# A two-layer perceiver on one core: order of the work at the entry of layer 1, and the norm and idle stretches of the last feed-forward

## The diff under test

At the entry of layer 1 all 28 matmuls of the first chunk move ahead of the turning of the queries and of the own projection; its squares, values and normalisation move forward on ScalarE and VectorE too. The own keys, scores, softmax and values move to later points, and the own softmax is issued in two parts. In the last feed-forward the two norms of the input become one, with the variance scaled by 1 + 1e-5 and 1e-10 added; one of three rounding instructions of the input goes, and one of two for the hidden values, without the clips that can't act. ScalarE norms tile 1 of the hidden values. Transposes whose output nothing reads are put in at three places on TensorE.

```diff
+def keep_running(nc, c, place, count):
+    for _ in range(count):
+        nc.tensor.transpose(place, c["ident"][:], c["ident"][:])
...
 # cross-attention of layer 1, TensorE
                 project_queries(q)
+            keys_values(0, 0, 28)
+            turn_queries()
             project_own()
-            turn_queries()
...
+                if n == 3:
+                    own_values()
                 if 0 <= n - 1 < N:
                     turn_keys(n - 1)
-                if n == 3:
-                    own_values()
...
-                    if n < N:
+                    if 0 < n < N:
                         keys_values(n, (0, 5, 10, 15, 20, 24)[i - 2], (5, 10, 15, 20, 24, 28)[i - 2])
-                    if n == 1 and i == 3:
+                    if n == 1 and i == 2:
+                        turn_own_keys()
+                    if n == 1 and i == 4:
                         own_scores()
-                if n == 0:
-                    turn_own_keys()
-                if n == 2:
-                    turn_own_probs()
+                    if n == 2 and i == 5:
+                        turn_own_probs()
...
 # ScalarE
             entry_rstds(1)
+            squares_of_keys(0)
+            copy_values(0)
             queries_high(1)
+            keys_rstd(0)
             queries_high(0)
...
-                if n == 3:
-                    copy_own_probs()
...
                 if n == 1:
+                    own_keys()
                     own_exps()
-                if n < N:
+                if n == 2:
+                    copy_own_probs()
+                if 0 < n < N:
                     squares_of_keys(n)
                     copy_values(n)
                     keys_rstd(n)
-                    if n == 0:
-                        own_keys()
...
 # VectorE
             heads_normed(1, ps[:, SCORE + 1, :], 1, q_normed)
+            variances(0)
             queries_full(0)
             queries_full(1)
+            keys_normed(0)
             queries_low()
...
                 if n == 1:
-                    own_softmax()
-                if n < N:
+                    own_keys_masked()
+                    own_softmax(0)
+                if 0 < n < N:
                     variances(n)
...
-                if n < N:
+                if 0 < n < N:
                     keys_normed(n)
-                if n == 0:
-                    own_keys_masked()
+                if n == 1:
+                    own_softmax(1)
...
 # self-attention of layer 1, TensorE, last slot
+                    if s == NS - 1:
+                        pe.wait_ge(t_copied, 2 * s)
+                        keep_running(nc, c, t_ps[:, 0, 0:P], 32)
                     turn(s)
...
 # last feed-forward, ScalarE
+                if n < QT:
+                    nc.scalar.activation(logvar[:, q], mv[:, q, 1], ACT.Ln, bias=eps_twice[:],
+                                         scale=1.0 + 1e-5).then_inc(log_done, 1)
...
+            act.wait_ge(shift_made, 1)
+            for half in range(2):
+                cols = slice(half * HALF, (half + 1) * HALF)
+                nc.scalar.activation(h[:, 1, cols], h[:, 1, cols], ACT.Identity, scale=rstd[:, 1:2],
+                                     bias=shift[:]).then_inc(h_normed, 1)
...
 # TensorE
             pe.wait_ge(h_ready, 8)
+            keep_running(nc, c, y_ps[:, 0, 0:P], 20)
+            pe.wait_ge(moments_done, 2 * QT)
+            keep_running(nc, c, y_ps[:, 0, 0:P], 30)
+            pe.wait_ge(rounded, 1)
...
 # VectorE
-                for n, source in enumerate((x, xn)):
-                    statistics(source[:, q, :], q, 0)
-                    moments(q, 1)
-                    normalise(source[:, q, :], xn[:, q, :], q, 2 * q + n)
+                statistics(x[:, q, :], q, 0)
+                moments(q, 1)
+                normalise(x[:, q, :], xn[:, q, :], q, q)
...
-                then_wait(nc.vector.tensor_scalar(src, src, ROUND, 127.0, ALU.subtract, ALU.min))
-                nc.vector.tensor_scalar(inq[:, q, :], src, -128.0, None, ALU.max).then_inc(in_ready, 1)
+                nc.vector.tensor_scalar(inq[:, q, :], src, ROUND, 127.0, ALU.subtract, ALU.min).then_inc(in_ready, 1)
...
-                normalise(h[:, q, :], h[:, q, :], q, 2 * QT + q)
+                if q == 0:
+                    normalise(h[:, 0, :], h[:, 0, :], 0, QT)
+                    dve.wait_ge(moments_done, 2 * QT)
+                    dve.wait_ge(rstd_done, 2 * QT)
+                    nc.vector.tensor_scalar(shift[:], mv[:, 1, 0:1], rstd[:, 1:2], -1.0, ALU.mult,
+                                            ALU.mult).then_inc(shift_made, 1)
+                else:
+                    dve.wait_ge(h_normed, 2)
...
-                    then_wait(nc.vector.tensor_scalar(src, src, inv_step[:], 127.0, ALU.mult, ALU.min))
-                    nc.vector.tensor_scalar(src, src, -128.0, ROUND, ALU.max, ALU.add).then_inc(rounded, 1)
+                    nc.vector.tensor_scalar(src, src, inv_step[:], ROUND, ALU.mult, ALU.add).then_inc(rounded, 1)
```

More of the change, by code:

```diff
@@ L1925, in own_keys_masked, with own_softmax @@
                                         .to_broadcast([P, NG, HG * DCA]), ALU.mult).then_inc(own_k_masked, 1)
-            def own_softmax():
+            def own_softmax(part):
                 as_groups = lambda t: t.rearrange("p (g w) -> p g w", w=DCA)
                 wide = best.unsqueeze(2).to_broadcast([P, QT * H, DCA])
[L1930 to L1933, removed]
+                if part == 0:
+                    dve.wait_ge(own_scored, 1)
+                    then_wait(nc.vector.tensor_reduce(best, as_groups(ps[:, OUT + 1, :]), AX_X, ALU.max))
+                    nc.vector.tensor_tensor(as_groups(own_probs), as_groups(ps[:, OUT + 1, :]), wide, ALU.subtract)\
+                      .then_inc(own_shifted, 1)
+                    return
                 dve.wait_ge(own_exped, 1)
@@ L2538, in feed_forward_1 @@
         peak, step, inv_step = t.sb("peak", [P, 1]), t.sb("step", [P, 1]), t.sb("inv_step", [P, 1])
-        scale, back = t.sb("scale", [P, 2, QT]), t.sb("back", [P, 1])
+        scale, back, eps_twice = t.sb("scale", [P, 2, QT]), t.sb("back", [P, 1]), t.sb("eps_twice", [P, 1])
+        shift = t.sb("shift", [P, 1])
+        shift_made, h_normed = t.sem("shift_made"), t.sem("h_normed")
         chain, moments_done, log_done, rstd_done = map(t.sem, ("chain", "moments_done", "log_done", "rstd_done"))
@@ L2559, in _ @@
             nc.gpsimd.memset(back[:], -ROUND).then_inc(back_made, 1)
+            nc.gpsimd.memset(eps_twice[:], 1e-10).then_inc(back_made, 1)
         @block.scalar
@@ L2563, in token_rstd @@
             def token_rstd(n):
-                q = slice(n // 2 % QT, n // 2 % QT + 1) if n < 2 * QT else slice(n % QT, n % QT + 1)
+                q = slice(n % QT, n % QT + 1)
                 act.wait_ge(moments_done, n + 1)
-                nc.scalar.activation(logvar[:, q], mv[:, q, 1], ACT.Ln, bias=c["eps5"][:]).then_inc(log_done, 1)
+                if n < QT:
+                    nc.scalar.activation(logvar[:, q], mv[:, q, 1], ACT.Ln, bias=eps_twice[:],
+                                         scale=1.0 + 1e-5).then_inc(log_done, 1)
+                else:
+                    nc.scalar.activation(logvar[:, q], mv[:, q, 1], ACT.Ln, bias=c["eps5"][:]).then_inc(log_done, 1)
                 act.wait_ge(log_done, n + 1)
                 nc.scalar.activation(rstd[:, q], logvar[:, q], ACT.Exp, scale=-0.5).then_inc(rstd_done, 1)
+            act.wait_ge(back_made, 2)
             for q in range(QT):
-                token_rstd(2 * q)
-                token_rstd(2 * q + 1)
+                token_rstd(q)
                 act.wait_ge(in_turned, q + 1)
@@ L2581, in _ @@
             for q in range(QT):
-                token_rstd(2 * QT + q)
-            act.wait_ge(back_made, 1)
+                token_rstd(QT + q)
+            act.wait_ge(shift_made, 1)
[3 more added lines that the diff above has]
+                                     bias=shift[:]).then_inc(h_normed, 1)
             for q in range(QT):
```

## The computation

```python
# layer 1, cross-attention: the last 16 context rows ("own" keys and values, DCA) have weights
# and a softmax of their own; the other 4080 rows are the main keys
y_dca, y_main = y[:, -DCA:, :], y[:, :-DCA, :]
kv_dca = (y_dca @ Wkv_dca + bkv_dca).reshape(b, DCA, 2, H, HD)
k_dca, v_dca = _ln(kv_dca[:, :, 0], kn_dca_w, kn_dca_b), kv_dca[:, :, 1]
q = _ln((x @ Wq + bq).reshape(b, s1, H, HD), qn_w, qn_b)
kv = concatenate([y_main @ Wk + bk, y_main @ Wv + bv]).reshape(b, s2, H, 2 * HD)
k, v = _ln(kv[..., :HD], kn_w, kn_b), kv[..., HD:]
ctx = _attn(qT, kT, vT) + _attn(qT, k_dcaT, v_dcaT)          # then @ Wo + bo

# layer 1, feed-forward: the caller norms x, and _bitlinear norms it once more
def _bitlinear(x, w, b):
    xn = _layer_norm(x)                      # eps 1e-5
    xq = _activation_quant(xn)               # 127 / max|x|, round, clip to -128..127
    return einsum(xq, _weight_quant(w)) + b
h = gelu(_bitlinear(_layernorm(x), w1, b1))  # 512 -> 2048
x = x + _bitlinear(h, w2, b2)                # 2048 -> 512
```

## Baseline

| | |
|---|---|
| time, median of 3 runs | 1817.29 us (1815.18 to 1819.25) |
| the profiled execution | 1820.15 us, span in the trace 1818.4 us |
| TensorE matmul busy | 1673.2 us (92%) |
| VectorE busy | 1181.9 us (65%) |
| ScalarE busy | 1157.8 us (64%) |
| mean granted TensorE clock | 0.944 |
| layer-1 cross-attention begins | at 1155 us of the span |
| last feed-forward begins | at 1769 us of the span |

### Profiler output for the unedited kernel

How to read it: one execution, slowest core, us unless ns; L and a number is a source line. 1 busy time by engine, 2 the same in 40 slices (tenths; PEclk the granted TensorE clock), 3 DMA queues, 4 the chain that set the end, 5 groups by cost and what they waited for, 6 DMA issues and landing times. The chain is left out here.

```text
span 1818.4 us, 32506 instructions
## 1 busy us (share of the span) xinstructions
PE 1673.2 (92%) x10402; PEld 1297.7 (71%) x10402; DVE 1181.9 (65%) x2772; ACT 1157.8 (64%) x2333; POOL 443.1 (24%) x333
## 2 busy tenths in 40 slices
PE   7799999999999999999989999879999999884665
PEld 5588888888888888888875847467777777552332
DVE  5767777667777677777630621557777777538977
ACT  5788888788888788888841411136666666526824
POOL 1111111111111121111100000025555465510920
PEclk9999999999999999999999999979999999995557
DMA  5300000000000000000036043132222222630000
GB/s 199 102 1 7 6 3 6 6 3 6 6 3 6 6 3 6 6 3 3 4 107 233 1 143 123 24 82 71 74 66 72 65 71 69 212 128 30 2 1 12
DMA packets 54418, 89.41 MB, mean 49 GB/s; under 512 B 9633, under 2 KB 19369, under 8 KB 53682
## 3 DMA queue, kind: packets, MB, share of 16 engines
q1 hardware_dynamic: 53746, 87.65, 15.8%
q10 hardware_dynamic: 576, 0.52, 0.1%
HBM read 60.88 MB, written 0.52 MB: 34 GB/s over the span
## 5 line engine op out<-in xcount | busy, mean ns | idle before, releaser
L338 PE MATMUL cross_pc_ps<-layer_ctx_hl,cross_pt_hi 128*128 128x512 f32 x1024 | 370.0, 401 | 1.4 <-DVE cross_pt_lo L580 1.4
L663 POOL TENSOR_TENSOR cross_squares<-cross_squares 64x512 f32<-64x512 f32 x128 | 165.9, 1296 | 738.1 <-ACT cross_squares L445 738.1
L340 PE MATMUL cross_pc_ps<-layer_ctx_hl,cross_pt_lo 128*128 128x256 f32 x1024 | 286.8, 280 | 0.0
L597 DVE CUSTOM_DVE_ANT_0 cross_probs<-cross_s_ps,cross_rrms 128x512 f32<-128x512 f32 x256 | 166.8, 689 | 121.3 <-ACT cross_rrms L457 118.0
L580 DVE TENSOR_TENSOR cross_pt_lo<-cross_t_ps,cross_pt_hi 128x512 fp32r<-128x512 f32 x256 | 177.1, 692 | 102.3 <-ACT cross_pt_hi L475 95.4
L1961 DVE TENSOR_REDUCE cross_chunk_max<-cross_ps 128x1 f32<-128x512 f32 (+1 forms) x256 | 172.0, 687 | 86.0 <-PE cross_ps L1561 84.0
L338 PEld LDWEIGHTS cross_pc_ps<-layer_ctx_hl,cross_pt_hi 128*128 128x128 f32 x1024 | 192.8, 188 | 46.2 <-ACT cross_pt_hi L475 1.6
L475 ACT ACTIVATE cross_pt_hi<-cross_t_ps 128x512 fp32r<-128x512 f32 x256 | 152.3, 595 | 110.9 <-PE cross_t_ps L327 110.9
L1712 ACT ACTIVATE cross_probs<-cross_ps 128x512 f32<-128x512 f32 x256 | 145.4, 596 | 83.6 <-PE cross_ps L1591 77.3
L340 PEld LDWEIGHTS cross_pc_ps<-layer_ctx_hl,cross_pt_lo 128*128 128x128 f32 x1024 | 193.5, 189 | 4.1
L464 ACT ACTIVATE cross_probs<-cross_probs,cross_negmax 128x512 f32<-128x512 f32 x256 | 182.9, 715 | 1.9 <-DVE cross_rowsum L609 1.9
(11 more groups left out here) (391 smaller groups left out, 3483.6 us busy)
## 6 DMA issues: line engine op xcount, KB each, us to landing
cross_stacks<-cross_k_hi SPq DMA_DIRECT2D x256, 64.0 KB, 2.0
cross_stacks<-cross_k_lo SPq DMA_DIRECT2D x128, 64.0 KB, 2.0
queries_wq<-in_wq SPq DMA_DIRECT2D x4, 1024.0 KB, 7.5
queries_raw<-in_ctxT SPq DMA_DIRECT2D x8, 512.0 KB, 4.9
queries_raw<-in_ctx SPq DMA_DIRECT2D x8, 512.0 KB, 4.1
layer_rows_w<-in_wo SPq DMA_DIRECT2D x4, 1024.0 KB, 9.3
layer_wide_w<-in_wq_s SPq DMA_DIRECT2D x4, 1024.0 KB, 12.9
layer_rows_w<-in_wo_s SPq DMA_DIRECT2D x1, 4096.0 KB
```

What stands on the lines that cost most here:

```text
L338: nc.tensor.matmul(pc_ps[:, q, :], pt_hi[:, q, cols], ctx_hl[:, tile, :], start=(tile == 0), stop=False)
L340: last = nc.tensor.matmul(pc_ps[:, q, 0:CD], pt_lo[:, q, cols], ctx_hl[:, tile, 0:CD], start=False, stop=(tile == NT - 1))
L597: nc.vector.tensor_tensor_reduce(out=probs[:, ch, q, :], in0=s_ps[:, q, :], in1=rrms[:], scale=1.0, scalar=LOWEST, op0=ALU.mult, op1=ALU.m ...
L663: nc.gpsimd.tensor_tensor(squares[:, 0, :], squares[:, 0, :], squares[:, 1, :], ALU.add).then_inc(added, 1)
```

## Measured

New time over old: 0.995, so faster.

| | before | after |
|---|---|---|
| time, median | 1818.37 us (1815.18 to 1819.25, 6 runs) | 1811.20 us (1806.42 to 1813.31, 6 runs) |
| ratio, with its 95% interval | | 0.995 (0.9939 to 0.996) |
| the profiled execution | 1820.15 us, span 1818.4 | 1811.09 us, span 1809.4 |
| TensorE matmul busy | 1673.2 us (92%) | 1681.6 us (93%) |
| VectorE busy | 1181.9 us | 1173.7 us |

The kernel is faster by 0.5%, 7.2 us by the medians and 9.1 by the ratio; 15 were forecast, with a range of 1796 to 1810 us. The median lies 1.2 us above that range; 1817.3 us less the 9.1 us of the ratio is 1808.2 us, inside it. The two traces split the 9.1 us of their own spans by stage.

The account below looks back on a forecast made before the run. The prediction took chains between engines, not one engine's throughput, to bound the kernel where the change acts. Its terms, 6 + 1 + 5.2 + 3 = 15 us, gave 1802 us from 1817.3, range 1796 to 1810.

Parts of the forecast that it names:

- The entry: Layer-1 entry: preparing the first chunk's keys before the own keys closes TensorE's 4.3 us hole, keeps the clock up; 6 us gained.
- Copies that land late: Layer-1 entry: later waits for query and key copies to land may eat some gain, so 6 us of 6.4 taken.
- The end of self-attention: End of self-attention: 32 unread transposes in a 5.04 us idle time overrun it a little, speed the projection; about 1 us gained.
- The price: Unread transposes at the end of self-attention: 0.27 us each at the low clock, 8.5 us for 32, half if high.
- The feed-forward's input: Feed-forward input: the second normalisation, 2.16 us, and one rounding step, 0.43 us, leave the chain; 5.2 us for two tiles.
- The feed-forward's end: Feed-forward end: 1.9 us from the clock, about 1.2 us from fewer roundings and tile 1's normalisation on ScalarE; together about 3.
- the term for the clock: Feed-forward end: tile 0's 16 matmuls fall from 5.53 us towards tile 1's 3.64 if transposes keep the clock up; 1.9 us.

## Afterwards

### Why the prediction had the direction right and the size too large

- **Main cause of the measured gain.** The kernel is 0.5% faster (1811.2 us beside 1818.4, 9.1 us by the ratio) for what happens behind the cross-attention: end of self-attention 1.73 us, feed-forward up to the gelu table load 3.89, from there to the end 1.39, 7.0 us together. With the whole entry put back to the old order the kernel took the same time, 1811.14 us, ratio 0.9951 against 0.995. Without the unread transposes 3.65 of these 7.0 us are left: 4.8 us of shorter norm and rounding in the feed-forward, less 1.15 us at the end of self-attention, where the code was then that of before and the clock rose later. From the first query projection of layer 1 to the end the gain is 6.2 us. The other 2.9 us of the two traces lie ahead of it, in code that wasn't changed; the traces show them there by 100 us of the span and not what made them.
- **The entry, the step that failed.** The forecast was that moving the first chunk's keys ahead closes a hole of 4.3 us in TensorE's work and keeps the clock up, for 6 us. The first chunk's keys did come 5.6 us sooner (25.28 us from the first query projection and not 30.90). But the next chunk's came 5.8 us later behind them (19.61 us and not 13.78). The move had put the masking of the own keys on VectorE behind the preparation of the next group's weights, whose load stands in SyncE's queue behind the copies of the queries. VectorE waited 4.6 us for that load, the mask behind it, and TensorE, whose own scores need the mask, stood 4.5 us. In that stall the clock fell to its low level (1.00 up to 1184.5 us, 0.50 from 1184.6, own scores from 1185.7), and the own scores took 3.65 us instead of 1.97. With the mask alone moved ahead of that wait the kernel took 1804.4 us (ratio 0.9914), with the load alone issued earlier 1803.6 us (0.9906). From the first query projection to the end that is 645.6 and 645.8 us, against 653.0 in both the changed kernel and the one with the old entry. So the 6 us were there to be had, and one instruction behind a late load cost them. The clock didn't stay up even then: with the load moved it was 0.50 from 1187.8 to 1194.4 us, and in the kernel before from 1184 to 1204.2. By the Trainium skill (TensorE: Matmul & The Clock Gate, section "Architectural detail: the array is 16× 32×32, not 1× 128×128") VectorE's queue is strictly first in, first out; the trace agrees: the mask's input was there at 1180.6 us, and it ran at 1185.2, right behind the two preparing instructions.
- **Copies that land late.** The forecast set 0.4 us aside for waits on the copies of queries and keys. They were no cause of the loss: with the stall gone, TensorE waited for key copies 2.3 us with the mask moved and 2.1 with the load moved, and both kernels were still 7 us faster than the changed kernel.
- **The end of self-attention.** The forecast was that 32 unread transposes, put into 5 us of idle time, speed up the work behind them by 1 us. Measured were 1.7 us between the kernels before and after, and 2.9 between those with and without the transposes; 1.15 of the 2.9 is the later rise of the clock just named. The clock rose about 4.6 us after they began, while TensorE did nothing else, and they ran over the gap by 0.7 us (the turning began 1.77 us behind the last reciprocal, and 1.10 before), which the six quicker transposes, 0.82 us and not 1.60, gave back. The price was wrong: the forecast took 0.27 us for each unread transpose from six that are read, and 32 took 5.95 us, 0.19 each. The sign of each part was right, the size low.
- **The feed-forward's input, a second step that failed.** The forecast was that a norm of 2.16 us and a rounding of 0.43, gone for each of two tiles, shorten the kernel by 5.2 us. They left VectorE's chain as forecast, but only 3.9 us came out. Tile 1's rounded input was ready at 1775.4 us, and TensorE took it up at 1776.9, since tile 0's first product, 5.31 us at the low clock in part, was still running. The forecast had no term for that product: once the VectorE chain is shorter, it is TensorE that ends last there.
- **The feed-forward's end.** The forecast was 3 us, of which 1.9 from tile 0's product with the second weights at the full clock; measured were 1.4. The product took 5.22 us against 5.53: the clock was 1.00 from 1788.8 us, through the rest of the unread transposes and the turning, and fell to 0.50 at 1795.6, as the product began. The 50 transposes took 7.35 us, 0.15 each and not 0.27, and ended 1.6 us before the hidden values could be turned. With ten more of them that product took 3.63 us and the stretch 1.6 us less. Here the term for the clock was mis-sized, 0.3 us and not 1.9.
- **Smaller stretches.** The last chunks of the cross-attention took 1.6 us more, and the self-attention 0.8. In the changed kernel the clock was low for 3.3 us once more in the first of them (granted clock 0.50 from 1560.1 to 1563.4 us, 1.00 at the same work before). Over all kernels the first stretch took 47.1 to 48.8 us and the second 150.6 or 151.4. In the first, both kernels with the old entry took 47.2 us and five of six with the new one 48.5 to 48.8, but the sixth 47.1; in the second, the kernel with the old entry and the rest of the change took 151.4. So the first may be the new entry's doing, and this stays open.

### What to carry to other kernels

When work is moved forward on one engine, write down for each other engine what now stands ahead of the piece that the mover still needs: a late load, needed only much later, becomes a wait of everything that stands behind its first user in the same queue. Where a wait is removed from a chain, ask at once which engine's work ends last next. Filling idle time of TensorE with unread work can pay when it ends close to where the real work begins; in the feed-forward, where it left a gap of 1.6 us, it brought 0.3 us, and 1.9 with the gap cut to 0.5.

### What the runs showed of the hardware that was not expected

- Unread f32 transposes alone raise the granted clock. In the changed kernel TensorE ran only them from 1753.4 to 1759.3 us, and the windows show the clock rise:

```profile
1756.00:1757.60 1.60, 1.60 (x10) 1.60 (x9) 1.60 (x17) 0.00 (x0) 0.00 (x0) 0.50 0.00 0
1757.60:1759.20 1.60, 1.60 (x15) 1.60 (x14) 0.10 (x1) 1.56 (x6) 0.00 (x0) 0.87 0.00 0
```

  Without them it stayed at 0.50 up to 1773.3 us. The Trainium skill (TensorE: Matmul & The Clock Gate, section "Part 4: PE-mode transpose") says that the full clock doesn't engage for transposes in transpose mode. The trace names these transposes MATMUL and doesn't show their mode; for them the measurement says otherwise, 0.50 and then 0.87.
- The clock also falls where TensorE is hardly idle: in the changed kernel it was 0.50 from 1772 to 1774 us, with 2.00 of 2.00 us busy, after idle times of 0.4 and 0.7 us. Tile 0's first product took 5.31 us there; without the unread transposes the clock was 1.00 at this product, and it took 3.63.
- Unchanged code reached the entry of layer 1 at moments that differed by up to 2.9 us between traces, as much as some of the effects looked for. So small effects were read from stretches between marks. Some of these repeat closely: 25.26 to 25.28 us to the first chunk's keys in six kernels with the new entry, 30.90 in both with the old. Others don't: the next stretch took 19.57 to 20.06 us in three kernels with the same code there, and the last chunks 47.1 to 48.8.
